# A composite convolution split into two phases, its weights placed by DMAs, and two weight packages split at another place

## The chip, the cores and the metric

The kernel runs on one core of a Trainium2 chip. The metric is the device time of one execution in microseconds (us), lower is better. All arithmetic that matters is in fp32: each product of fp32 numbers is made as three products of the engine's faster fp32r form (high·high, high·low, low·high), so every weight and every input of TensorE exists as a high part and a low part.

## The reference, cut to what matters

The input is 64 samples of 32 channels by 512 positions. There are two layers of the form x = x + FFN(cond(x)). cond is a chain of four modulated convolutions of kernel size 3 (same, up, same, down), whose weights depend on the sample:

```python
for i, typ in enumerate(('same', 'upsample', 'same', 'downsample')):
    s = style @ mod_w[i].T + mod_b[i]
    weight = SCALE * w * s[:, None, :, None]
    demod = rsqrt(sum(weight * weight, axis=(2, 3)) + EPS)
    out = conv(out, weight * demod) + b          # up and down with a blur

# FFN of layer 0: 2048 rows of 512
scores = sigmoid(x @ gate_w.T) + bias; the 4 best of 16 experts, weights normed
out = sum over the 4 of cw * (silu(x @ Wg) * (x @ Wu)) @ Wd + shared expert
# FFN of layer 1
result = x @ W_base + b_base + the 2 best of 8 low-rank experts
```

## The kernel before

**Names.** Four samples of 32 channels are 128 rows, a group g; there are 16 groups (NG) and 8 pairs of groups (NB), and a loop iteration i treats groups 2i and 2i+1. c is the layer.

**The composite kernel.** The four convolutions of a sample are one linear map, folded by the kernel into 9 taps (K0) of 32x32. TensorE makes them backwards with stages a3, a2 (`back2`), a1 (`back1`), a0 (`back0`); after each, ScalarE writes the high part (`a0_high`) and VectorE the low part (`a0_low`). In layer 0 the four samples' blocks go straight to the diagonal of `kernel0` (the tile `composite`, 128x128 for each tap, double-buffered by g % 2), in 4 ScalarE operations (L533) and 4 VectorE operations (L580) for a group. In layer 1 all taps are made ahead, compactly, into `kernels1`, and `place_kernel` (L549, ScalarE) copies them onto the diagonal.

**The application.** `apply` is 9 taps x 3 products = 27 matmuls of 512 columns (L639) into `bank[u]`; the input rows are `xin`, split high (`x_high`) and low (`x_low`) from `xrow`, which SyncE (SP) loads. `conv_rows` scales the bank into `crow`; the three positions at each end are made apart (`edges`). `turn_rows` turns `crow` (8 matmuls of 128 columns), the turned rows are split into `xT` for the gate (`gate`, L657 and L658), and `keep_crow` stores `crow` as tokens. `ranks` are the small matmuls that number the tokens for their experts.

**The expert part.** GpSimd (POOL) scatters each group's tokens to their places in `sorted_x` (`scatters(i)`: load `prow`, 8 indirect DMAs), and fills the rest with 16 indirect DMAs of zeros (`pads`, L1869). It also loads 18 packages of weights (`load_pack`) and splits them high and low (`split_pack`, in halves). Package 0 is the shared expert's, packages 1 to 16 the experts'. Packages 0 to 2 are split during the convolution of layer 0, in quarters, between its scatters. The 16 shared tiles run first (the shared stage), then 80 expert tiles, for which SP loads `tin` from `sorted_x` once all scatters and pads have landed.

**Layer 1.** `combine` sums the expert rows on VectorE into `csum`, SP stores them as `x_rows` (`keep_x1`) and loads them again as `xrow` (`load_x1`), then the convolution, the base product (12-matmul pieces of L639), the low-rank experts and the result (`yo`) follow.

**What sets the order.** Every engine runs its list in the order of the source; semaphores join them. SP and POOL each hold one such list, in which a DMA that waits holds back the DMAs behind it.

## Time and profile before

| what | value |
|---|---|
| three runs | 1075.36, 1077.68, 1078.84 us; median 1077.68 |
| the profiled execution | 1079.13 us, of which the span is 1077.3 |
| mean granted TensorE clock | 0.951 of full speed |
| busy | PE 977.1, VectorE (DVE) 483.5, ScalarE (ACT) 386.7, POOL 412.6 us |
| DMA | 160.96 MB, 67179 packets |

A stage is a stretch of the span. In the rows of the section below PE is TensorE's matmuls, PEld its weight loads, SPq, ACTq and POOLq DMA issues by those engines. A row of a timeline begins with its start and its length in us; in brackets stands how long the engine was idle ahead of it and what ended that. The line numbers are those of the kernel before.

### The profile page before, as it was taken

The page shows a single profiled execution, that of the slowest core. Times are in us where ns is not written, and L with a number is a line of the kernel's source. Part 1 is how long each engine was busy: PE and PEld are TensorE (multiplying, and loading weights), DVE is VectorE, ACT ScalarE, POOL GpSimd, SP SyncE. Part 2 cuts the span into 40 slices and gives each one's busy share as a digit, 9 for nine tenths or more (in the row PEclk, how much of TensorE's full clock was granted, in tenths as well). Part 3 has the DMA queues.
Part 4 walks back from the last instruction along what each step waited for, and adds up shares of the span by engine and source line. Part 5 has one row for each costly group of instructions (what it writes and reads, how often), then busy time and mean ns, then how long its engine had stood idle before and what let it go on. Part 6 is the DMA issues. An engine that isn't in the chain of part 4 may idle for free.

```text
span 1077.3 us, 16888 instructions
## 1 busy us (share of the span) xinstructions
PE 977.1 (91%) x4926; PEld 809.9 (75%) x4927; DVE 483.5 (45%) x1305; ACT 386.7 (36%) x831; POOL 412.6 (38%) x340
## 2 busy tenths in 40 slices
PE   6899998988998999999799999999687988789997
PEld 6778887877776777777577777777587767668886
DVE  6735666534462423232232232322298655354455
ACT  3334343322333333333233333333245332325331
POOL 4312365556582233084996600000357524400010
PEclk9889999987999999999899999999799888889999
DMA  6501345456874454556565333333457624521121
GB/s 158 179 30 40 109 146 215 160 216 243 293 244 156 158 158 115 157 178 213 196 217 175 97 115 99 107 107 117 130 186 238 221 108 166 195 78 60 59 78 58
DMA packets 67179, 160.96 MB, mean 149 GB/s; under 512 B 12736, under 2 KB 12736, under 8 KB 64448
## 3 DMA queue, kind: packets, MB, share of 16 engines
q1 hardware_dynamic: 37920, 64.69, 20.9%
q0 software_dynamic: 15392, 70.56, 18.8%
q10 hardware_dynamic: 13824, 25.17, 6.1%
q8 instruction: 23, 0.38, 0.1%
q14 instruction: 20, 0.16, 0.1%
HBM read 100.55 MB, written 59.83 MB: 149 GB/s over the span
## 4 chain that ended last, share of the span: by engine, by line
PE 73%; DVE 15%; DMA 3%; ACT 3%; issue 2%; POOL 2%; SPq 1%; ACTq 0%; POOLq 0%; DVEq 0%
PE bank L639 55%; PE bank L649 5%; PE bank L1096 4%; DVE csum L1642 4%; DVE A L580 2%; DVE composite L580 2%; PE bank L1114 2%; PE bank L752 2%; PE bank L657 1%; DMA x_rows<-csum 1%; POOL pack L1798 1%; DMA xrow<-x_rows 1%; ACT composite L533 1%; PE bank L703 1%; PE bank L658 1%
## 5 line engine op out<-in xcount | busy, mean ns | idle before, releaser
L639 PE MATMUL bank<-pack,xT 128*128 (+1 forms) x1344 | 366.2, 413 | 16.9 <-DVE yo L1714 7.6
L639 PEld LDWEIGHTS bank<-pack,xT 128*128 128x128 f32 x1344 | 243.5, 192 | 63.6 <-issue 9.9
L639 PE MATMUL bank<-xin,composite 128*128 128x512 f32 x864 | 218.2, 411 | 13.2 <-DVE composite L580 13.2
L639 PEld LDWEIGHTS bank<-xin,composite 128*128 128x128 f32 x864 | 168.3, 197 | 53.6 <-DVE composite L580 15.2
L639 PE MATMUL bank<-pack,zT 128*128 (+1 forms) x576 | 151.7, 399 | 7.0 <-DVE zT L1587 6.8
L1582 DVE TENSOR_TENSOR xT<-bank,xT 128x512 fp32r<-128x512 f32 x96 | 66.3, 692 | 190.3 <-ACT xT L877 188.0
L639 PEld LDWEIGHTS bank<-pack,zT 128*128 128x128 f32 x576 | 105.8, 189 | 37.7 <-issue 9.3
L649 PE MATMUL bank<-A,back_taps 128*128 128x224 f32 (+2 forms) x720 | 110.3, 314 | 22.7 <-DVE A L580 16.8
L649 PEld LDWEIGHTS bank<-A,back_taps 128*128 128x128 f32 x720 | 103.7, 207 | 26.6 <-DVE A L580 15.3
L567 ACT ACTIVATE crow<-bank,beta,scl 128x506 f32<-128x506 f32 x32 | 24.8, 775 | 220.3 <-PE bank L639 156.3
L1795 POOL CAST pack<-rawp 128x1552 fp32r<-128x1552 f32 (+1 forms) x32 | 40.9, 1277 | 152.0 <-DVE xin L624 59.6
L892 ACT ACTIVATE ty<-bank 128x512 f32<-128x512 f32 x96 | 57.4, 598 | 109.6 <-PE bank L639 109.6
L1798 POOL TENSOR_TENSOR pack<-rawp,pack 128x1552 fp32r<-128x1552 f32 (+1 forms) x32 | 93.2, 2912 | 3.5
L1911 POOL DMA_INDIRECT gath<-tile_y,yslot x64 | 66.3, 1036 | 71.3 <-DVE csum L1642 48.6
L1592 DVE TENSOR_TENSOR z<-bank,sg 128x256 f32<-128x256 f32 x96 | 40.8, 425 | 90.3 <-ACT sg L887 90.3
L1848 POOL DMA_INDIRECT sorted_x<-prow,slot x64 | 62.1, 970 | 48.5 <-DMA prow<-token_x 31.4
L1889 POOL TENSOR_TENSOR csum<-csum,gath 128x512 f32<-128x512 f32 x16 | 20.7, 1295 | 142.5 <-DMA gath<-token_y 142.4
L887 ACT ACTIVATE sg<-bank 128x256 f32<-128x256 f32 x96 | 36.9, 385 | 101.6 <-PE bank L639 101.6
L877 ACT ACTIVATE xT<-bank 128x512 fp32r<-128x512 f32 x96 | 57.1, 596 | 42.5 <-ACT ty L892 37.5
L1894 POOL TENSOR_TENSOR res<-res,bb 128x512 f32<-128x512 f32 x16 | 20.2, 1283 | 119.0 <-DMA res<-x_rows 119.0
L1587 DVE TENSOR_TENSOR zT<-bank,zT 128x256 fp32r<-128x256 f32 x96 | 40.4, 421 | 46.1 <-ACT zT L882 46.1
L1096 PE MATMUL bank<-con,tin 128*128 128x128 f32 x384 | 60.2, 281 | 0.2 <-issue 0.2
(286 smaller groups left out, 1134.2 us busy)
## 6 DMA issues: line engine op xcount, KB each, us to landing
tin<-sorted_x SPq DMA_DIRECT2D x80, 256.0 KB, 3.1
tile_y<-ty ACTq DMA_DIRECT2D x80, 256.0 KB, 3.5
rawp<-in_packs POOLq DMA_DIRECT2D x13, 1552.0 KB, 7.7
raw<-in_packs POOLq DMA_DIRECT2D x5, 1552.0 KB, 8.7
xrow<-in_x SPq DMA_DIRECT2D x16, 256.0 KB, 2.6
token_x<-crow SPq DMA_DIRECT2D x16, 256.0 KB, 2.2
prow<-token_x POOLq DMA_DIRECT2D x16, 256.0 KB, 3.4
tin<-token_x SPq DMA_DIRECT2D x16, 256.0 KB, 3.2
```

Of the source, the lines that this page charges most:

```text
L580: return dve.scalar_tensor_tensor(out=dst, in0=src, scalar=scale, in1=high.bitcast(F), op0=MUL, op1=SUB)
L639: mm = pe.matmul(dst, lhs(p), rhs(q), start=start and k == 0, stop=stop and k == n - 1)
L649: mm = pe.matmul(dst, lhs(p), rhs(q), start=k == 0, stop=k == n - 1, skip_group_check=True)
L877: act.activation(xT[:, u, 0, :, :].rearrange("p c t -> p (c t)"), bank[6 + u][:, :], ACT.Copy)\
L892: act.activation(ty[:, u, :], bank[4 + u][:, :], ACT.Copy).then_inc(s_ty, 1)
L1096: mm = pe.transpose(bank[6 + u][:, j * P:(j + 1) * P], tin[:, u, j * P:(j + 1) * P], ident)
L1582: tt(xT[:, u, 1, :, :].rearrange("p c t -> p (c t)"), bank[6 + u][:, :], xT[:, u, 0, :, :].rearrange("p c t -> p (c t)").bitcast(F), SUB). ...
L1642: ins = dve.scalar_tensor_tensor(out=csum[:, u, :], in0=gath[:, u, k, :], scalar=wnow[:, u, k:k + 1], in1=csum[:, u, :], op0=MUL, op1=ADD)
L1795: pool.tensor_copy(pack[:, place(m), 0, cols], raws[RAW[m]][:, cols]).then_inc(s_pk_hi, 1)
L1798: ins = pool.tensor_tensor(pack[:, place(m), 1, cols], raws[RAW[m]][:, cols], pack[:, place(m), 0, cols].bitcast(F), SUB)
L1848: pool.indirect_dma_start(out=xs, out_offset=bass.IndirectOffsetOnAxis(ap=slot[:, g, k:k + 1], axis=0), in_=prow[:, u, :], in_offset=None) ...
L1911: pool.indirect_dma_start(out=gath[:, u, k, :], out_offset=None, in_=ys, in_offset=bass.IndirectOffsetOnAxis(ap=yslot[:, g, k:k + 1], axis ...
```

## The change

1. **Two phases.** The partitions of `xin` and `kernel0` are now (phase of the position, sample of a pair, channel): a position is even or odd, and a group is two pairs of samples. `apply` is 2 pairs x 5 steps x 3 products = 30 matmuls of 256 columns. The weights' high and low parts are interleaved in memory and each is read with a step of two elements.
2. **Placing.** In both layers the taps are made compactly, in one ScalarE and one VectorE operation for a group, and brought to `kernel0` by 8 DMAs for a group (32 partitions x 5 x 128 elements, 160 pieces of 512 B each, together 640 KB). In layer 0 SP issues them for even groups and ScalarE for odd ones; in layer 1 SP for all.
3. **Rows.** `xrow` comes in two DMAs (one for a phase), in layer 0 into a single buffer. `conv_rows` is 7 operations instead of 2, the split of `xT` 2 instead of 1, `keep_crow` 4 DMAs instead of 1. `out_scales` (16 small ScalarE operations) brings scale and bias into the new order of partitions, once for each layer; the second time stands ahead of the first shared tile.
4. **Order.** TensorE's list in the loop of layer 0 now has `back1` ahead of `turn_rows`, the first `back0` ahead of the second `apply`, and `ranks` last.
5. **Row order of the weights.** A package is loaded by 5 DMAs instead of 1 (4 of 64 partitions x 2 x 512 elements, and the rest).
6. **GpSimd.** Packages 1 and 2 are no longer split in quarters during the convolution, but in halves after `load_pack(4)`, ahead of the last `scatters`.

```diff
+        def taps_of(c, g, part):
+            return compact(c, g)[:, PART2 + part:PART2 + K0 * PART2:2]
+        def place_kernel(eng, c, g):
+            u = g % 2
+            if g > 1:
+                eng.wait_ge(s_conv[c], g - 1)
+            else:
+                eng.wait_ge(s_blank, 1 + c)
+            hold(eng, s_a0, NG * c + g + 1)
+            for pair in range(2):
+                for b in range(2):
+                    src = compact(c, g)[(2 * pair + b) * C:(2 * pair + b + 1) * C, :]
+                    for q in range(2):
+                        first = (1 - q) * PART2
+                        eng.dma_start(kernel0[64 * q + C * b:64 * q + C * b + C, u, pair, :, b, :].bitcast(F),
+                                      src[:, first:first + STEPS5 * 2 * PART2]
+                                      .rearrange("p (d n) -> p d n", d=STEPS5).bitcast(F))\
+                           .then_inc(s_placed[c][u], 16)
...
+            def both_phases(dst, rows, loaded):
+                for q in range(2):
+                    sp.dma_start(dst[64 * q:64 * q + 64, :, 0:L - q], rows.rearrange("(a p) l -> p a l", a=2)[:, :, q:L])\
+                      .then_inc(loaded, 16)
...
+            load_x(1)
+            load_x(2)
             for u in range(2):
-                load_x(2 + u)
+                place_kernel(sp, 0, u)
             sp.wait_ge(s_fw[1], 1)
             sp.dma_start(fw1d, fw[1][:, :, :].rearrange("p k n -> p (k n)")).then_inc(s_fw_out, 16)
             for i in range(NB):
                 for u in range(2):
+                    if 2 * i + 3 + u < NG:
+                        load_x(2 * i + 3 + u)
                     keep_crow(2 * i + u)
-                    if 2 * i + 4 + u < NG:
-                        load_x(2 * i + 4 + u)
+                    if i + 1 < NB and u == 0:
+                        place_kernel(sp, 0, 2 * i + 2)
...
                 if g < 2:
                     load_x1(g)
+                    place_kernel(sp, 1, g)
             for i in range(NB + 2):
                 for u in range(2):
                     if 2 * i + 2 + u < NG:
                         load_x1(2 * i + 2 + u)
+                if i + 1 < NB:
+                    place_kernel(sp, 1, 2 * i + 2)
                 for g in SUMS.get(i, ()):
                     summed(g)
                 for u in range(2):
...
                 for u in range(2):
                     if 0 <= 2 * i - 4 + u < NG:
                         store_out(2 * i - 4 + u)
+                if i + 1 < NB:
+                    place_kernel(sp, 1, 2 * i + 3)
...
+        def a0_high(act, c, g):
+            act.wait_ge(s_p0, c * NG + g + 1)
+            if c == 0 and g > 1:
+                act.wait_ge(s_placed[0][g % 2], 128 * (g // 2))
+            act.activation(taps_of(c, g, 0), bank[4 + g % 2][:, 0:K0 * C], ACT.Copy,
+                           scale=mod_s[:, c, 0, g:g + 1]).then_inc(s_a0h, 1)
...
+        def out_scales(act, c):
+            for pair in range(2):
+                for b in range(2):
+                    rows = slice((2 * pair + b) * C, (2 * pair + b + 1) * C)
+                    for p in range(2):
+                        to = slice((2 * b + p) * C, (2 * b + p + 1) * C)
+                        act.activation(out_scale[to, c, 0, pair, :], scl[rows, c, 3, :], ACT.Copy)
+                        ins = act.activation(out_scale[to, c, 1, pair, :], beta[rows, c, :], ACT.Copy)
+            ins.then_inc(s_vec[c], 1)
+            act.wait_ge(s_vec[c], 1)
...
-            act.activation(crow[:, u, 3:L - 3], bank[u][:, 3:L - 3], ACT.Identity,
-                           scale=scl[:, c, 3, g:g + 1], bias=beta[:, c, g:g + 1])
-            act.activation(both_ends(crow, u, 3), edges[:, c, :, :, g], ACT.Copy).then_inc(s_crow[c], 1)
+            halves = crow[:, u, :].rearrange("p (a t) -> p a t", a=2)
+            for pair in range(2):
+                ins = act.activation(halves[:, pair, 1:PH - 1], bank[u][:, pair * PH + 1:(pair + 1) * PH - 1], ACT.Identity,
+                                     scale=out_scale[:, c, 0, pair, g:g + 1], bias=out_scale[:, c, 1, pair, g:g + 1])
+            ins.then_inc(s_inner[c], 1)
+            act.activation(halves[:, :, 0:PH:PH - 1], edges_p[:, c, 0::2, :, g].rearrange("p e a -> p a e"), ACT.Copy)
+            act.wait_ge(s_inner[c], g + 1)
+            for b in range(2):
+                for p, at_ in ((0, 1), (1, PH - 2)):
+                    rows = slice((2 * b + p) * C, (2 * b + p + 1) * C)
+                    ins = act.activation(halves[rows, :, at_], edges_p[rows, c, 1, :, g], ACT.Copy)
+            ins.then_inc(s_crow[c], 1)
...
-            products(pe, bank[u][:, :],
-                     [(lambda p, n=n: kernel0[:, u, p, n, :], lambda q, n=n: xin[:, u, q, 2 * REACH - n:2 * REACH - n + L])
-                      for n in range(K0)]).then_inc(s_conv[c], 1)
+            for pair in range(2):
+                mm = products(pe, bank[u][:, pair * PH:(pair + 1) * PH],
+                              [(lambda p, d=d: kernel0[:, u, pair, d, :, :].rearrange("k b n -> k (b n)")[:, p::2],
+                                lambda q, d=d: xin[:, u, q, pair, 2 * REACH - d:2 * REACH - d + PH])
+                               for d in range(STEPS5)])
+            mm.then_inc(s_conv[c], 1)
...
+                if n < NB:
+                    if i > 2:
+                        pe.wait_ge(s_ranked, i - 2)
+                    back1(pe, n)
                 if i > 1:
-                    ranks(i - 2, 3, (224, 480))
+                    pe.wait_ge(s_logit, i - 1)
                 if i > 0:
                     for u in range(2):
                         turn_rows(pe, 0, 2 * i - 2 + u)
                 if n < NB:
-                    if i > 1:
-                        pe.wait_ge(s_ranked, i - 1)
-                    back1(pe, n)
+                    back0(pe, 2 * n)
                 apply(pe, 0, 2 * i + 1)
                 if i > 0:
                     gate(i - 1)
                 if n < NB:
-                    for u in range(2):
-                        back0(pe, 2 * n + u)
-            ranks(NB - 2, 3, (224, 480))
+                    back0(pe, 2 * n + 1)
+                if i > 1:
+                    ranks(i - 2, 3, (224, 480))
+            pe.wait_ge(s_logit, NB - 1)
             for u in range(2):
                 turn_rows(pe, 0, NG - 2 + u)
+            pe.wait_ge(s_ranked, NB - 2)
+            ranks(NB - 2, 3, (224, 480))
             gate(NB - 1, LAST)
...
             def load_pack(m):
-                pool.dma_start(raws[RAW[m]], whole(m)).then_inc(s_raw[RAW[m]], 16)
+                to, sections = raws[RAW[m]], [(0, L)]
+                if m == NPACK - 1:
+                    sections.append((HC * L, NA))
+                end = 0
+                for at_, n in sections:
+                    end = at_ + HC * n
+                    of = a["packs"][m, :, at_:end].rearrange("p (j n) -> p j n", n=n)
+                    for p in range(2):
+                        for v in range(2):
+                            pool.dma_start(to[64 * v:64 * v + 64, at_ + 2 * p * n:at_ + (2 * p + 2) * n]
+                                           .rearrange("r (h n) -> r h n", n=n), of[p::2, v::2, :]).then_inc(s_raw[RAW[m]], 16)
+                pool.dma_start(to[:, end:PACK], a["packs"][m, :, end:PACK]).then_inc(s_raw[RAW[m]], 16)
...
             load_pack(4)
+            for m in range(EARLY_PACKS, 3):
+                split_pack(m)
+                load_pack((2, 5, 3)[m])
             scatters(NB - 1)
```

How the lists of the engines change, at the three places that matter below. TensorE in one iteration of the loop of layer 0: before (`A` and `back_taps` are `back2`, `back1` and `back0`; `xin,composite` is `apply`; `con,crow` the turning),

```order
L649 MATMUL bank<-A_57,back_taps_50 128x2x192 x9
L639 MATMUL bank<-xin,composite 128x512 x27
...
L703 MATMUL bank<-con,crow 128x128 x8
L649 MATMUL bank<-A_52,back_taps_50 128x2x128 x18
L639 MATMUL bank<-xin,composite 128x512 x27
...
L649 MATMUL bank<-A_53,back_taps_50 128x224 x18
```

and of the change (the five rows with 128x16 are `ranks`):

```order
L723 MATMUL bank<-A_57,back_taps_50 128x2x192 x9
L713 MATMUL bank<-xin,composite 128x256 x30
L723 MATMUL bank<-A_52,back_taps_50 128x2x128 x18
L781 MATMUL bank<-con,crow 128x128 x8
L723 MATMUL bank<-A_53,back_taps_50 128x224 x9
L713 MATMUL bank<-xin,composite 128x256 x30
...
L723 MATMUL bank<-A_53,back_taps_50 128x224 x9
L1114 MATMUL bank<-picked,con 128x16
L1117 MATMUL bank<-before,con 128x16
```

Each `apply` has half the columns in nearly as many matmuls, and half of `back0` (9 of 18) has moved between the turning and the second `apply`.

POOL from the end of the convolution to the expert tiles: before (`raw` and `rawp` are the buffers that packages are loaded to, `prow` a group's tokens),

```order
L1848 DMA sorted_x<-prow,slot 34816x512 x8
L1791 DMA raw_56<-in_packs 128x3104
L1842 DMA prow<-token_x 128x512 x2
L1848 DMA sorted_x<-prow,slot 34816x512 x8
L1866 MEMSET zero 128x512
L1869 DMA sorted_x<-zero,padi 34816x512 x16
L1795 CAST pack<-rawp 128x1552
```

and of the change:

```order
L1959 DMA sorted_x<-prow,slot 34816x512 x8
L1900 DMA raw_56<-in_packs 64x2x512 x4
L1902 DMA raw_56<-in_packs 128x1056
L1906 CAST pack<-rawp 128x1552
L1909 TENSOR_TENSOR pack<-rawp,pack 128x1552
...
L1900 DMA rawp<-in_packs 64x2x512 x4
L1902 DMA rawp<-in_packs 128x1056
L1953 DMA prow<-token_x 128x512 x2
L1959 DMA sorted_x<-prow,slot 34816x512 x8
L1980 MEMSET zero 128x512
L1983 DMA sorted_x<-zero,padi 34816x512 x16
```

Two packages are split and two more loaded between `load_pack(4)` and the load of `prow` for the last scatters; the rows left out are the second split.

SP in one iteration of layer 1: before (`csum` and `gath` are loads for the combine, `res` and `out` the result's),

```order
L440 DMA x_rows<-csum 128x512
L435 DMA csum<-in_x 128x512
L436 DMA gath<-token_y 128x512
L451 DMA res<-x_rows 128x512 x2
L455 DMA out<-yo 128x512 x2
L446 DMA xrow<-x_rows 128x512 x2
```

and of the change:

```order
L503 DMA x_rows<-csum 128x512
L498 DMA csum<-in_x 128x512
L499 DMA gath<-token_y 128x512
L514 DMA res<-x_rows 128x512 x2
L518 DMA out<-yo 128x512 x2
L402 DMA composite<-kernels1a 32x5x128 x8
L419 DMA xrow<-x_rows 64x2x512
L419 DMA xrow<-x_rows 64x2x511
L419 DMA xrow_b<-x_rows 64x2x512
L419 DMA xrow_b<-x_rows 64x2x511
L402 DMA composite<-kernels1a 32x5x128 x8
```

The 8 placements of an odd group now stand ahead of the next iteration's `xrow`, and those of an even group behind it.

## Rows read from the trace of the kernel before

**Rows 1.** Stages: stretch, length, each engine's busy time, granted clock, DMA share, GB/s.
```profile
58.00:243.30 185.30, 170.20 (x958) 146.59 (x956) 96.03 (x272) 72.50 (x161) 79.04 (x78) 0.97 0.38 134
243.30:346.00 102.70, 91.76 (x444) 74.28 (x444) 46.68 (x133) 33.76 (x70) 54.81 (x53) 0.93 0.70 238
838.50:959.40 120.90, 100.53 (x469) 83.52 (x469) 63.74 (x194) 38.64 (x80) 45.60 (x41) 0.88 0.43 149
959.40:1077.30 117.90, 111.44 (x542) 92.01 (x542) 55.21 (x192) 36.42 (x86) 15.23 (x12) 0.96 0.22 74
```
**Rows 2.** The page's costliest groups: all applications of both layers (busy, mean ns, idle before).
```profile
L639 PE MATMUL bank<-xin,composite 128*128 128x512 f32 x864 | 218.2, 411 | 13.2 <-DVE composite L580 13.2
```
**Rows 3.** Timeline of one iteration of layer 0's loop.
```profile
126.96 6.57 PE L639 MATMUL bank<-xin,composite 128*128 128x512 f32 x27 [1.65 <-DVE composite L580]
...
127.49 0.84 ACT L514 ACTIVATE A<-bank,scl 128x256 fp32r<-128x256 f32 x2
...
135.46 2.43 PE L649 MATMUL bank<-A,back_taps 128*128 128x256 f32 x18
...
135.82 0.20 ACT L569 ACTIVATE crow<-edges 128x6 f32<-128x6 f32 x1
...
136.05 0.34 SPq L387 DMA_DIRECT2D token_x<-crow  x1
...
137.73 6.44 PE L639 MATMUL bank<-xin,composite 128*128 128x512 f32 x27
...
146.99 4.05 ACT L533 ACTIVATE composite<-bank,mod_s 32x288 fp32r<-32x288 f32 x8 [0.45 <-PE bank L649]
...
151.19 1.19 PE L639 MATMUL bank<-xin,composite 128*128 128x512 f32 x4 [1.66 <-DVE composite L580]
```
**Rows 4.** Timeline of TensorE at the last iteration of that loop.
```profile
225.78 9.24 PE L639 MATMUL bank<-xin,composite 128*128 128x512 f32 x27 [3.23 <-DVE composite L580]
```
**Rows 5.** Timeline of SP's issues in the setup.
```profile
4.49 6.82 SPq L374 DMA_DIRECT2D x_ends<-in_x  x2
```
**Rows 6.** DMA issues by group: KB each, median us from issue to landing.
```profile
tin<-sorted_x SPq DMA_DIRECT2D x80, 256.0 KB, 3.1
...
xrow<-in_x SPq DMA_DIRECT2D x16, 256.0 KB, 2.6
...
xrow<-x_rows SPq DMA_DIRECT2D x16, 256.0 KB, 4.7
```
**Rows 7.** Timeline of the shared stage: POOL, SP and TensorE.
```profile
271.37 0.58 POOL L1791 DMA_DIRECT2D raw<-in_packs  x1
...
282.32 1.00 POOL L1848 DMA_INDIRECT sorted_x<-prow,slot  x1 [7.34 <-DMA prow<-token_x]
...
293.03 0.97 POOL L1869 DMA_INDIRECT sorted_x<-zero,padi  x1 [0.28 <-POOL zero L1866]
...
313.10 1.49 POOL L1795 CAST pack<-rawp 128x1552 fp32r<-128x1552 f32 x1
...
330.24 4.25 SPq L403 DMA_DIRECT2D tin<-sorted_x  x2
...
346.23 1.03 PE L1096 MATMUL bank<-con,tin 128*128 128x128 f32 x8
```
**Rows 8.** Timeline of the expert tiles: two splits back to back, and TensorE's wait.
```profile
510.58 1.48 POOL L1795 CAST pack<-raw 128x1552 fp32r<-128x1552 f32 x1 [15.41 <-PE bank L639]
...
521.12 0.55 POOL L1791 DMA_DIRECT2D raw<-in_packs  x1 [0.30 <-POOL pack L1798]
...
532.36 2.92 PE L639 MATMUL bank<-pack,xT 128*128 x6 [6.02 <-POOL pack L1798]
```
**Rows 9.** The chain that ended last, within layer 1's convolution, in order of time.
```profile
926.52 7.59 DMA xrow<-x_rows
...
935.41 0.69 DVE yo L1714
936.15 5.49 PE bank L639 x12
```

263 lines of the change are left out of this document (142 added, 121 removed).

## The prediction

> **What bounds the kernel now.** I read the stages first [rows 1]: TensorE is busy for 170 of the 185 us of layer 0's convolution loop, 92 of 103 in the shared stage, 111 of 118 late in layer 1, and least, 101 of 121, early in layer 1. So TensorE's work is the time in most places, and the groups of the page say how much of it the change touches: the applications, 864 matmuls, are busy for 218 us [rows 2]. Then a timeline of one iteration of the loop [rows 3], for what stands between two applications: it repeats after 151.19 − 126.96 = 24.2 us, of which the two applications take 6.57 + 6.44, and before the first TensorE waits 1.65 us for VectorE's part of the composite kernel, since 8 block operations of 0.5 us on ScalarE and as many on VectorE stand behind `back0`. Then the chain of waits in early layer 1 [rows 9]: it goes through the load of `xrow` (7.59 us) and `yo`, not through the applications. A step that shortens applications therefore pays in the loop and late in layer 1, hardly early in layer 1.
>
> **Layer 0's loop: −46 us.** An application becomes 30 matmuls of 256 columns. The trace has 18 of that size in `back1`, each with its own weights, in 2.43 us [rows 3]: 0.135 each, tail included. Half of a 512-column one is 6.57 / 27 / 2 = 0.122. So 30 take 3.65 to 4.05 us; I take 3.8 instead of 6.5, and two save 5.4. The wait of 1.65 us for the block operations is gone as such, for the taps now take one operation of 0.5 us on each engine. The period without new waits is 24.2 − 5.4 − 1.65 = 17.2 us.
>
> The new wait is for the placement. From the end of `back0` it takes 1.2 us (two operations of 0.5 and their hand-overs), 8 issues of 0.34 each [rows 3] = 2.7, and a landing of 2.6 us as `xrow` has it in this stage, or 4.7 as under load [rows 6]: 6.5 to 8.6 us. (The number of pieces adds nothing: `x_ends` issues 4096 in 6.82 us [rows 5], so 1280 need 2.1, less than the issues.) What covers it for an even group: the second application (3.8), and the work between it and the next iteration (151.19 − 137.73 − 6.44 = 7.0, less the wait, 5.4); of that half of `back0` has gone ahead and `ranks` come in, of about 1 us each. So 9 us of cover. For an odd group ScalarE issues the DMAs behind two splits, of which one pair takes 0.84 [rows 3], together some 1.6: 8.1 to 10.2 us, against `ranks` and `back2` (2 to 2.6 of the 5.4), the first application, and the work between the two (137.73 − 126.96 − 6.57 = 4.2 [rows 3]): 10 to 10.6. Both are on the edge, so I put 0.8 us of waiting on an iteration. 24.2 − 18.0 = 6.2 us, times 185.3 / 24.2 = 7.65 iterations: 47, less 1 for the filling of the first. If nothing waits it is −53; with 3.5 us of waits in each it is −27. The further operations for rows, edges and `crow` (5 small ones of 0.2 us for a group [rows 3]) lie on ScalarE, busy for 72 of 185 us, and cost nothing while TensorE has 17 us of work in an iteration; without that cover they are 2 us in each.
>
> **Between the loop and the shared tiles: +2.** `out_scales` for layer 1 stands on ScalarE between the last gate and the split of the first shared tile: 16 operations of 0.1 to 0.2 us, 1.6 to 3.2.
>
> **The shared stage on GpSimd: +5.** Before, POOL issues `load_pack(4)` at 271.37, waits for `prow` until 282.32, scatters, begins its 16 pads at 293.03 and is through at 313.10 [rows 7]. SP issues the first expert tiles at 330.24 and TensorE turns them at 346.23; with a landing of 3.1 [rows 6] the issue could come at 343, and the pads, if they land as late after their issue, had landed at 316. So there are 27 us of slack. Now two splits of 10.5 us (510.58 to 521.12 [rows 8]) stand in between, and three package loads of 5 issues instead of one of 1, at 0.58 each: 2.9 × 3 − 0.6 = 8.1. That delays the pads by 29 us, to 316 + 29 = 345, and the first tile to 348; as scatters(6) itself may end 2 us later against the end of the faster loop, 350. That is 2 to 4 us later than 346.2, and a pause of TensorE is followed by slow matmuls: after an idle 3.23 us an application took 9.24 instead of 6.57 [rows 4]. Together +5. Bounds: 0, if the chain of POOL is as far along as before; +15, if the two newly issued packages, of 1.5 MB each, hold the load of `prow` up once more as `load_pack(4)` did (7.34 us).
>
> **The expert tiles: +2.4.** Where two splits follow each other TensorE waits 6.02 us for the second [rows 8]; between them stands one load, now 5 × 0.56 instead of 0.55, so 2.2 us more, once. Elsewhere POOL waits for TensorE and the extra issues are hidden.
>
> **Layer 1: −4, from two parts.** Late, TensorE bounds: the stage is five iterations in 117.9 us [rows 1], 23.6 each, and two applications save 5.4, so 18.2. But SP's order now chains the end of an odd application → 8 placements (2.7) → `xrow` (4 issues, 1.4, landing 3.1 to 7.6 [rows 9]) → high and low part (0.65 and 0.7) → result and `yo` (0.7) → base product (5.5) → application (3.8): 18.5 to 23 us. At 20.8 it lets through 2.8 us in each of 5 iterations, −14. Early, the chain of rows 9 runs through `xrow`, and placements ahead of it lengthen it by 2.7 plus 0.6 for what their 640 KB take from it (an estimate: `xrow` lands 2.1 us later here than in layer 0 [rows 6], and I take about a quarter of that): 3.3 us in each of 3 iterations, +10. Bounds: −16 (nothing lost early, 3 us gained in each late iteration), +12 (the late gain lost too). In the stage before, kernel making on TensorE is untouched, and one operation replaces `place_kernel`'s four on ScalarE: 0. The setup has more small DMAs on SP behind `x_ends`, whose 4096 pieces occupy SP for 6.82 us [rows 5]; they are not first needed there: 0, within −2 to +3.
>
> **Sum.** −46 + 2 + 5 + 2.4 − 4 = −40.6. The profiled execution took 1079.1 us (1077.3 of span), 1.4 above the median of the runs, so 1038.5 by it, and I say 1039.
>
> **Rivals.** (a) *The weights' step of two elements halves the weight load.* No row has strided weights. At half rate a matmul takes 0.22 to 0.25 us, an application 6.6 to 7.5, no less than now. Then the loop gives back only its wait (−1.65 + 0.8, 7 us over all), while GpSimd, `out_scales`, the expert wait and early layer 1 cost 2 + 5 + 2.4 + 12: +14, 1093, slower. It decides from 0.2 us for a matmul on. Nothing in the trace speaks for or against. The Trainium skill (SBUF — State Buffer, Door 1: The DMA port swizzle, the note on cachelines) says that up to 4 fp32 may be strode over within a 16-byte line at full bandwidth; by it the step costs nothing, which no run shown here bears out yet.
>
> (b) *The placements land late.* Eight DMAs at a time, while GpSimd scatters and packages load; if each group's placement is 2 to 3 us beyond its cover, the application after that pause runs at the lower of TensorE's two levels, 1.2 GHz instead of 2.4, as in rows 4 (9.24 against 6.57; for the shorter one 1.5 us more). 3.5 us in an iteration gives −27 instead of −46: 1058; 5 us gives 1070. For it: `xrow` takes 4.7 us under load [rows 6]. Against it: at the rate of rows 5 the pieces are through before the last issue. Its extreme is that the eight run wholly behind each other: 8 × 2.6 = 21 us for a placement, and with the application between two of them an iteration of 25, no gain, +6 in the loop and 1090 with the other terms. The Trainium skill (DMA: Bandwidth & Descriptors, rules for kernel authors) says that two transfers to disjoint partition halves serialize, since they share the same DMA engines, and these eight are such pieces. Rows 5 do not bear it out as a landing for each, as the two transfers there are issued without a pause between them.
>
> (c) *Costs of the two serial lists, POOL's and SP's, at their upper bounds* (+15 instead of +5, or +12 instead of −4): 1049 to 1055.
>
> (d) *Everything is covered*: −53 in the loop, −16 in layer 1, 0 in the shared stage: 1079 − 53 + 2 + 2 − 16 = 1014; half of it, 1025.
>
> **Chances.** The forecast's case (1028 to 1048) 0.48, (c) 0.15, (b) 0.2, of which 0.03 without a gain, (d) 0.08, (a) 0.09. About 0.3% (3 us) is what a measurement of this kernel can tell from no change. Faster: 0.48 + 0.15 + 0.17 + 0.08 = 0.88, less 0.04 for (b) and (c) together: 0.84; the same 0.05; slower 0.11. The range leaves out (a), the worst of (b) and the best of (d): 1018 to 1068.
>
> **What would show it.** Right: applications of 3.7 to 4.0 us with x30, iterations of 17 to 19.5 us in the loop, which ends at about 196; waits for `composite<-kernels0` DMAs under 1.5 us; pads ending 28 to 32 us later against the end of the loop; the wait at the second split near 8.4 us; late iterations of layer 1 some 3 us shorter, early ones up to 5 longer, with DMA `composite` or `xrow` as the releaser of ScalarE. Wrong: applications above 5 us (a); TensorE waiting over 2 us for `composite` in most iterations and a granted clock well under 0.97 in the loop (b); a gap of over 10 us ahead of the first expert tile (c); a loop above 165 us or below 130.

## The result and the profile after

The changed kernel takes 1090.43 us (median of 4 runs, 1089.07 to 1092.13), the kernel before 1076.52 beside it (1071.53 to 1078.84): a ratio of 1.0136 [1.0096, 1.0177], slower by 14 us where 1039 was predicted. The profiled execution took 1092.13 us, its span is 1090.3, its mean granted clock 0.902. Here and below medians are of all executions of a kernel, and ratios to the kernel before leave out executions more than 1.5% above the fastest of the same kernel.

The stages of the changed kernel that answer to [rows 1], with the same columns:

```profile
58.40:215.40 157.00, 131.60 (x995) 127.48 (x993) 63.55 (x237) 67.43 (x207) 59.98 (x65) 0.92 0.80 231
215.40:332.40 117.00, 96.67 (x457) 77.38 (x456) 55.96 (x142) 36.89 (x93) 85.19 (x78) 0.89 0.72 231
...
831.00:982.50 151.50, 85.85 (x494) 77.94 (x493) 66.66 (x225) 26.65 (x94) 46.71 (x44) 0.74 0.60 168
982.50:1090.30 107.80, 91.20 (x566) 81.03 (x566) 54.49 (x210) 30.07 (x112) 15.22 (x12) 0.94 0.49 135
```

Compare each length with TensorE's busy time behind it: layer 0's loop fell from 185 to 157 us and has 25 us without TensorE (15 before), and early in layer 1 TensorE is busy for only 86 of 151.5 us (101 of 121 before), at a granted clock of 0.74 (0.88 before). For comparison between kernels I cut all traces at the same events: *loop* from the first layer-0 application to the end of the last, *shared* from there to the first expert tile's turning, *expert* to its last matmul, *kernels* to layer 1's first application, *layer 1* to TensorE's last operation (in brackets: up to the turning of the fourth iteration, and from there). In us, one profiled execution each:

| kernel | loop | shared | expert | kernels | layer 1 (early + late) | span |
|---|---|---|---|---|---|---|
| before | 185.1 | 103.0 | 410.4 | 81.9 | 235.6 (121.0 + 114.6) | 1077.3 |
| after | 157.0 | 117.0 | 412.0 | 86.6 | 256.0 (151.5 + 104.5) | 1090.3 |
| after − before | −28.1 | +14.0 | +1.6 | +4.7 | +20.4 (+30.5 − 10.1) | +13.0 |

With 0.3 us of the setup the terms give the 13.0. Two executions of layer 1 with the same code there (e3, e6 below) took 249.3 and 253.5: up to 7 us of such a figure is scatter. The stage *kernels* scatters as much: five executions with the same code there (e8, e9, e11, e12, e13) took 78.6 to 87.2.

The page's group of all applications, which answers to [rows 2], and its groups of placements (KB each, median us from issue to landing):

```profile
L713 PE MATMUL bank<-xin,composite 128*128 128x256 f32 x960 | 137.6, 307 | 16.0 <-DMA composite<-kernels 14.8
...
composite<-kernels SPq DMA_DIRECT2D x72, 80.0 KB, 2.5
...
composite<-kernels1a SPq DMA_DIRECT2D x64, 80.0 KB, 5.4
composite<-kernels1b SPq DMA_DIRECT2D x64, 80.0 KB, 3.4
```

Applications cost 138 us instead of 218, a saving of 80, and no application waits for VectorE any more; the waits are now for placements. One iteration of the loop, as [rows 3] showed it:

```profile
122.57 3.77 PE L713 MATMUL bank<-xin,composite 128*128 128x256 f32 x30
...
124.42 4.09 ACTq L402 DMA_DIRECT2D composite<-kernels  x6
...
128.62 0.67 ACT L611 ACTIVATE xin<-xrow 128x512 fp32r<-128x512 f32 x1 [4.32 <-issue]
129.20 0.77 ACT L588 ACTIVATE A<-bank,scl 128x224 fp32r<-128x224 f32 x2
...
130.51 1.26 PE L723 MATMUL bank<-A,back_taps 128*128 128x224 f32 x9 [1.15 <-DVE A L662]
131.67 3.90 PE L713 MATMUL bank<-xin,composite 128*128 128x256 f32 x30
131.79 1.21 ACT L656 ACTIVATE xT<-bank 128x256 fp32r<-128x256 f32 x4
133.03 0.52 ACT L597 ACTIVATE kernels<-bank,mod_s 128x288 fp32r<-128x288 f32 x1
...
134.38 5.86 SPq L402 DMA_DIRECT2D composite<-kernels  x8
...
142.63 3.88 PE L713 MATMUL bank<-xin,composite 128*128 128x256 f32 x30 [1.58 <-DMA composite<-kernels]
```

The last row is the next iteration's first application, 20.1 us after the first row. Eight issues take 5.86 us on SP; on ScalarE (two of the eight stand ahead of the row shown) the input's split and `back0`'s operand, 128.62 and 129.20, can only begin behind them, and then TensorE waits for `back0`'s operand.

In the shared stage, VectorE, POOL and TensorE, rows in order of time:

```profile
225.26 0.18 DVE L1522 TENSOR_TENSOR before<-before,picked 128x16 f32<-128x16 f32 x1
...
250.16 3.51 POOL L1909 TENSOR_TENSOR pack<-rawp,pack 128x1552 fp32r<-128x1552 f32 x1
251.35 2.36 DVE L1519 TENSOR_TENSOR before<-before,picked 128x16 f32<-128x16 f32 x1
253.74 1.51 DVE L1520 TENSOR_TENSOR hot<-hot,rank 128x128 f32<-128x128 f32 x1
255.24 3.45 POOL L1909 TENSOR_TENSOR pack<-rawp,pack 128x1552 fp32r<-128x1552 f32 x1
255.28 3.44 DVE L1522 TENSOR_TENSOR before<-before,picked 128x16 f32<-128x16 f32 x1
...
260.30 2.93 PE L713 MATMUL bank<-pack,zT 128*128 128x512 f32 x6 [5.67 <-DVE zT L1686]
...
314.56 1.49 POOL L1906 CAST pack<-rawp 128x1552 fp32r<-128x1552 f32 x1
317.54 17.90 SPq L466 DMA_DIRECT2D tin<-sorted_x  x4
```

The same small VectorE operation takes 0.18 us at 225.26 and 3.44 at 255.28, where it ends at 258.72, within 0.04 us of GpSimd's subtraction (258.69); so does the one at 251.35 (253.71 and 253.67). Behind them wait the shared tiles' own operations and TensorE (5.67 us). The last two rows: POOL has issued its pads and goes on to the next split at 314.56, 99 us after the end of the loop (before: 313.10 [rows 7], 70 us after it). All scatters and pads have landed by 317.54, when SP issues the first expert tiles; TensorE turns them at 332.4, when the shared tiles are done.

Early in layer 1, on the chain that ended last ([rows 9] before):

```profile
897.37 5.57 DMA x_rows<-csum
...
904.86 0.59 SPq L402
...
910.60 0.62 SPq L419
911.26 7.14 DMA xrow<-x_rows
918.42 0.67 ACT xin L611
```

Eight placements stand on the chain itself, 5.74 us from 904.86 to 910.60, between the landing of the summed rows and the issue of their load.

### The profile page after: what moved, and what is told of

It reads as the page before. It is cut to its first block, busy times and chain, and to the rows that moved or that the text cites. A ratio compares the mean times of both kernels' runs of the same rounds, so it can differ in the third digit from the quotient of the medians.

```text
span 1090.3 us, 17649 instructions
## 1 busy us (share of the span) xinstructions
PE 909.9 (83%) x5022; PEld 778.9 (71%) x5023; DVE 459.3 (42%) x1335; ACT 361.2 (33%) x943; POOL 457.2 (42%) x408
## 4 chain that ended last, share of the span: by engine, by line
PE 50%; DVE 10%; DMA 9%; SPq 4%; POOL 3%; issue 2%; ACT 2%; ACTq 1%; DVEq 0%; POOLq 0%
PE bank L713 41%; PE bank L1191 4%; DMA xrow<-x_rows 4%; DVE csum L1741 3%; DMA x_rows<-csum 3%; SPq L402 3%; PE bank L1209 2%; PE bank L723 1%; POOL pack L1909 1%; DMA gath<-tile_y,yslot 1%; PE bank L831 1%; POOL gath L2025 1%; POOL pack L1906 1%; DMA composite<-kernels 1%; PE bank L731 0%
## 5 line engine op out<-in xcount | busy, mean ns | idle before, releaser
L713 PE MATMUL bank<-pack,xT 128*128 (+1 forms) x1344 | 371.8, 418 | 44.5 <-DVE yo L1813 31.4
L713 PEld LDWEIGHTS bank<-pack,xT 128*128 128x128 f32 x1344 | 247.3, 195 | 93.2 <-DVE yo L1813 32.2
L713 PE MATMUL bank<-pack,zT 128*128 (+1 forms) x576 | 153.4, 402 | 15.0 <-DVE zT L1686 14.8
L713 PE MATMUL bank<-xin,composite 128*128 128x256 f32 x960 | 137.6, 307 | 16.0 <-DMA composite<-kernels 14.8
L713 PEld LDWEIGHTS bank<-xin,composite 128*128 128x128 f32 x960 | 133.0, 218 | 19.2 <-DMA composite<-kernels 17.0
L723 PE MATMUL bank<-A,back_taps 128*128 128x224 f32 (+2 forms) x720 | 114.7, 319 | 36.3 <-DVE A L662 33.0
L723 PEld LDWEIGHTS bank<-A,back_taps 128*128 128x128 f32 x720 | 106.6, 211 | 40.4 <-DVE A L662 31.9
L696 DVE TENSOR_TENSOR xin<-xrow,xin 128x512 fp32r<-128x512 f32 x24 | 16.6, 693 | 132.4 <-ACT xin L611 132.4
L634 ACT ACTIVATE crow<-bank,out_scale 128x254 f32<-128x254 f32 x64 | 32.5, 559 | 111.0 <-PE bank L713 88.7
## 6 DMA issues: line engine op xcount, KB each, us to landing
tin<-sorted_x SPq DMA_DIRECT2D x80, 256.0 KB, 3.1
tile_y<-ty ACTq DMA_DIRECT2D x80, 256.0 KB, 3.6
rawp<-in_packs POOLq DMA_DIRECT2D x53, 256.0 KB, 5.3
raw<-in_packs POOLq DMA_DIRECT2D x20, 256.0 KB, 6.0
```

The source lines that it names most:

```text
L713: mm = pe.matmul(dst, lhs(p), rhs(q), start=start and k == 0, stop=stop and k == n - 1)
L723: mm = pe.matmul(dst, lhs(p), rhs(q), start=k == 0, stop=k == n - 1, skip_group_check=True)
```

## The experiments

**e1: layer 1's second placement moved behind the next rows' loads on SP.**

```diff
                         load_x1(2 * i + 2 + u)
+                if 0 < i < NB:
+                    place_kernel(sp, 1, 2 * i + 1)
                 if i + 1 < NB:
                     place_kernel(sp, 1, 2 * i + 2)
...
-                if i + 1 < NB:
-                    place_kernel(sp, 1, 2 * i + 3)
```

> The changed kernel with one edit: in layer 1 the 8 placements of an odd group stand behind the next iteration's loads of xrow in SP's list instead of ahead of them. Theory A (SP's list is the loss of layer 1: 5.6 us of placement issues stand on the chain between the stored rows and xrow, in at least three early iterations, and shift the late ones too): layer 1 from its first application, 259 us in the changed kernel, becomes 238 to 248, the whole 1068 to 1080. Rival B (the placements' 640 KB and 1280 pieces for a group slow whatever DMA runs beside them, wherever they are issued): layer 1 changes by less than 5 us, the whole stays at 1085 to 1091.

1080.31 us, 1.0027 [1.0007, 1.0048] to before; layer 1 240.1 (137.6 + 102.4), 15.9 less than after. The placements are gone from the chain, but the load is not faster:

```profile
902.27 0.62 SPq L419
902.94 10.53 DMA xrow<-x_rows
```

**e2: no placements in layer 1 beyond groups 0 and 1**, so the later groups are convolved with those kernels.

```diff
-                if i + 1 < NB:
-                    place_kernel(sp, 1, 2 * i + 2)
...
-            pe.wait_ge(s_placed[c][u], 128 * (g // 2 + 1))
+            pe.wait_ge(s_placed[c][u], 128 * (g // 2 + 1) if c == 0 else 128)
```

> The changed kernel with the placements of layer 1 left out for all groups but 0 and 1, so that later groups are convolved with the kernels of these two; all else is as it was. It prices all that the placements cost in layer 1, issue and traffic together. Theory A and rival B both: layer 1 from its first application becomes 225 to 238 us instead of 259, the whole 1057 to 1070; if e1_l1_x_first comes within 5 us of it, the order of issue was the cost, if it stays at the changed kernel's time while this one falls, it is traffic. Rival C (the longer row operations on ScalarE and VectorE, or the two-phase loads, are the loss): it falls by less than 8 us.

1079.29 us in one run; layer 1 238.3 (140.8 + 97.5), 1.8 less than e1. As far as the scatter lets it be told, what placements cost there is their place on SP, not their traffic. Layer 1 keeps 20 us more, early, than in the kernel before.

**e3: packages 1 and 2 split during the convolution again**, as before the change.

```diff
-            EARLY_PACKS, PIECES = 1, 4
+            EARLY_PACKS, PIECES = 3, 4
```

> The changed kernel with packages 1 and 2 split in quarters during the convolution of layer 0 again. Theory: the shared stage lost 14 us, since GpSimd's splits there slow VectorE operations that run beside them and TensorE waits for these; it becomes 104 to 109 us instead of 117, and the loop of layer 0 (157 us) keeps its length within 3 us, since GpSimd waits there for slots: the whole 1078 to 1083. Rival: the splits take the same from VectorE in the loop, which has become shorter and has less room: the loop grows by 8 to 15 us and the whole stays within 3 us of 1090.

1095.75 us, 1.0148 [1.0104, 1.0193]: the loop takes 171.3 (+14.3) and the shared stage 111.0 (−6.0). The size that the rival gave for the loop came, though the waits of TensorE that grew there are those for placements (27.1 us instead of 14.8), while those for VectorE's part of `back0`'s operand fell (6.0 instead of 10.4); why the placements come later was not followed. Moving the splits is not what cost the kernel its time. In the shared stage 8.0 of the 14.0 us stay although no split stands beside the ranking any more: TensorE is busy for 97.0 us as in after (92.0 before), at a granted clock of 0.88, and the first tile still waits 3.02 us.

**e4: the kernel before with that move alone.**

```diff
-            EARLY_PACKS, PIECES = 3, 4
+            EARLY_PACKS, PIECES = 1, 4
...
             load_pack(4)
+            for m in range(EARLY_PACKS, 3):
+                split_pack(m)
+                load_pack((2, 5, 3)[m])
             scatters(NB - 1)
```

> The kernel before with GpSimd's part of the change alone: packages 1 and 2 split in halves after the load of package 4, in the shared stage (packages still loaded by one DMA each). Theory: the shared stage grows by 6 to 12 us (slow VectorE operations beside the splits, and the pads later by 22 us against a slack of 27), and the loop of layer 0 shrinks by 0 to 2: 1082 to 1088. Rival (slack takes it all): 1075 to 1079.

1083.98 us, 1.0042 [1.002, 1.0065]: loop −4.7, shared +7.2 (5.2 of it are waits of TensorE). In the kernel before the move gives little and costs more.

**e5: e1 with each group's rows loaded once**, by one DMA of 64 partitions, and split in two operations of 64 partitions for each part.

```diff
-                for q in range(2):
-                    sp.dma_start(dst[64 * q:64 * q + 64, :, 0:L - q], rows.rearrange("(a p) l -> p a l", a=2)[:, :, q:L])\
-                      .then_inc(loaded, 16)
+                u = g % 2
+                sp.dma_start(xrow[64 * u:64 * u + 64, :, :], rows.rearrange("(a p) l -> p a l", a=2)).then_inc(loaded[u], 16)
```

> e1_l1_x_first with one more edit, in both layers: a group's rows are loaded once, by one DMA of 64 partitions (256 KB) into that half of xrow which its parity names, and both phases are taken from there by two operations of 64 partitions each on ScalarE and on VectorE; before, two DMAs brought every row twice (512 KB), in layer 0 into a single buffer. Theory D (the doubled loads are what the early iterations of layer 1 still lose, as xrow lands after 6.7 to 10.6 us there, and what holds ScalarE for 9 us in iteration 2 of the loop of layer 0): layer 1 from its first application becomes 226 to 234 us instead of 240, the loop of layer 0 148 to 154 instead of 157 to 160, the whole 1060 to 1070. Rival E (the landing is late by the traffic of gathers and stores beside it, not by the second copy): under 4 us in each of the two stages, or worse by the two added operations (1.4 us for a group): 1076 to 1086.

1081.87 us, 1.0021 [0.998, 1.0063]. The loop stays at 157.0; layer 1 is 5 us shorter early and 7 longer late than e1's, within scatter. Less the two added operations, the doubled load is not a cost of the loop.

**e6: no placements in layer 0 beyond groups 0 and 1** (later groups use those kernels).

```diff
-                    if i + 1 < NB and u == 0:
-                        place_kernel(sp, 0, 2 * i + 2)
...
-                if 0 < i < NB:
-                    place_kernel(act, 0, 2 * i + 1)
```

> The changed kernel with the placements of layer 0 left out for all groups but 0 and 1, so that later groups are convolved with the kernels of these two. It prices the wait for placements in the loop. If the issue of 5.2 us (forecast 2.7) and the landing are what keeps an iteration at 20 us, the loop becomes 140 to 147 us instead of 157, with iterations near 18. Rival F (the new order: the wait of the first back0 for VectorE's part of a1, 1.0 to 2.8 us, and the single buffer of xrow): the loop stays above 150.

1060.69 us in one run. Its loop:

```profile
62.00:188.80 126.80, 121.78 (x994) 119.86 (x994) 63.57 (x237) 68.21 (x207) 56.93 (x60) 1.00 0.66 203
```

126.8 us, so the placements, their issues and their traffic together, cost 30.2 of after's 157.0. Against after's row: TensorE's idle time falls from 25.4 to 5.0 us, and the same work takes it 121.8 instead of 131.6, at a granted clock of 1.00 (2.4 GHz throughout) instead of 0.92. Two thirds of the cost are the waits, one third the lower clock that went with them.

**e7: e1 with one operation instead of four in `conv_rows`' ends and 2 instead of 8 copies of the edges**; the end positions are then not sorted by phase.

```diff
-            for b in range(2):
-                for p, at_ in ((0, 1), (1, PH - 2)):
-                    rows = slice((2 * b + p) * C, (2 * b + p + 1) * C)
-                    ins = act.activation(halves[rows, :, at_], edges_p[rows, c, 1, :, g], ACT.Copy)
-            ins.then_inc(s_crow[c], 1)
+            act.activation(halves[:, :, 1], edges_p[:, c, 1, :, g], ACT.Copy).then_inc(s_crow[c], 1)
```

> e1_l1_x_first with fewer small operations on the ends of the rows, in both layers: 1 instead of 4 in conv_rows on ScalarE, 2 instead of 8 copies of edges on VectorE; positions near the middle of a row are then not what they should be. If these operations stand on the chain, TensorE's wait ahead of the turning falls from 1.33 to about 0.7 us in each late iteration of layer 1, and that for the copied edges from 8.8 to about 7: layer 1 from its first application 232 to 237 us instead of 240. If ScalarE and VectorE have room, under 2 us.

1072.4 us in one run; layer 1 232.0 (135.8 + 96.2), 8.1 less than e1, of which 6.2 late. There the operations that were to "cost nothing" stand between application and turning, whose wait falls from 1.33 us in after (first row) to 0.69 (second row):

```profile
1006.56 0.66 PE L781 MATMUL bank<-con,crow 128*128 128x128 f32 x4 [1.33 <-ACT crow L642]
...
992.29 0.66 PE L777 MATMUL bank<-con,crow 128*128 128x128 f32 x4 [0.69 <-ACT crow L639]
```

**e8: e5, with layer 1's first two placements issued by ScalarE, and `out_scales` of layer 1 in the loop's first iteration.**

```diff
-                    place_kernel(sp, 1, g)
...
+                if i == 0:
+                    act.wait_ge(s_bias_step, 8)
+                    out_scales(act, 1)
...
-            out_scales(act, 1)
...
+                if k in (NB - 2, NB - 1):
+                    place_kernel(act, 1, k - NB + 2)
```

> e5_x_once with two more edits: the placements of groups 0 and 1 of layer 1 are issued by ScalarE at the end of the stage in which the kernels of layer 1 are made, not by SP between the stores and loads of the sums (there each held the next store of sums for 5.5 us); and out_scales for layer 1 stands in the first iteration of the loop of layer 0, not ahead of the first shared tile. Theory: the stage in which kernels are made becomes 82 to 85 us instead of 87 to 89, the shared stage 2 to 3 us shorter: 5 to 9 us less than e5_x_once, 1053 to 1064, faster than the kernel before. Rival: a step that was hidden elsewhere becomes the bound, and it is within 3 us of e5_x_once.

1076.72 us, 1.0000 [0.9965, 1.0034]. The kernels stage falls by 5.2 against e5, to 82.1. The shared stage stays at 117.3: `out_scales` no longer holds up the first tile, whose wait falls from 3.02 to 0.56 us, but the two later ones, 6.06 and 3.22 in e5, are 3.25 and 6.88:

```profile
276.59 2.93 PE L714 MATMUL bank<-pack,zT 128*128 128x512 f32 x6 [6.88 <-DVE zT L1691]
```

**e9: e8 with layer 0's placement by operations**, 4 on ScalarE and 4 on VectorE for a group, instead of DMAs.

```diff
-                    place_kernel(act, 0, 2 * i + 1)
+                    copy_kernel(act, 0, 2 * i + 1)
...
+                if 0 < i < NB:
+                    copy_kernel(dve, 1, 2 * i + 1)
```

> e8_four_edits with the placements of layer 0 (from group 2 on) made by ScalarE and VectorE, 4 copies of 32 partitions x 640 elements each for a group, instead of 8 DMAs. Theory (the placement's 5.2 us of issue and its landing are what the loop loses: without any placement it took 126.8 us): four copies of 0.7 us, 2.8 us on each engine side by side, replace some 8 us, and the loop becomes 130 to 142 us instead of 157; the whole 1052 to 1064, faster than both kernels. Rival: ScalarE and VectorE have no room for 5.6 us more in an iteration of 17.5, and the loop stays above 148.

1075.51 us, 0.9943 [0.9902, 0.9984]. The loop's row (VectorE and ScalarE are the third and fourth engine):

```profile
59.70:214.90 155.20, 130.44 (x994) 127.52 (x994) 119.55 (x307) 120.80 (x293) 58.83 (x62) 0.95 0.47 148
```

Both engines are busy for 120 of 155 us, and TensorE waits some 2.6 us for `back0`'s operand in an iteration. The loop is not shorter.

**e10: after without layer 1's later placements and with e7's few operations**, so it leaves out what e2 and e7 do.

```diff
-                if i + 1 < NB:
-                    place_kernel(sp, 1, 2 * i + 3)
...
+            act.activation(halves[:, :, 1], edges_p[:, c, 1, :, g], ACT.Copy).then_inc(s_crow[c], 1)
```

> The changed kernel with two things left out: the placements of layer 1 from group 2 on (as in e2_l1_no_place), and most of the small operations on the rows' ends (as in e7_few_row_ops). If these two costs make up the loss of layer 1 and add, layer 1 from its first application becomes 228 to 232 us (256 less 18 and 8), a few us below the kernel before (235.6), not the 14 below that its shorter applications alone would give late. If a third cost is hidden under them, under 224 or over 236.

1067.78 us in one run; layer 1 228.8 (135.0 + 93.8). The two costs add up, and without them layer 1 is 6.8 us shorter than before; early, 14 us more than before still stand.

**e11: e9 with the pads ahead of the splits of packages 1 and 2.**

```diff
-            for m in range(EARLY_PACKS, 3):
-                split_pack(m)
-                load_pack((2, 5, 3)[m])
             scatters(NB - 1)
...
+            for m in range(EARLY_PACKS, 3):
+                split_pack(m)
+                load_pack((2, 5, 3)[m])
             split_pack(3)
```

> e9_place_by_engines with the splits of packages 1 and 2 and the loads behind them after the pads instead of ahead of the last scatters. Theory (the shared stage loses 7 us because VectorE operations of the ranking, on which TensorE waits in the first shared tiles, run at a tenth of their speed beside GpSimd's splits): the splits then meet other VectorE operations of the tiles; if the wait moves with them, the shared stage stays at 115 to 119 us; if only the ranking is that sensitive, it becomes 108 to 112, the whole 5 to 8 us less than e9.

1076.62 us, 0.995 [0.9913, 0.9987]. The shared stage falls by 8.9 against e9, to 101.7, and with it this wait of e9 is gone. The first and third row are e9's; the second is the same operation in e11, where no split runs beside it:

```profile
263.14 3.31 DVE L1639 TENSOR_TENSOR plan<-plan,con 128x16 f32<-128x16 f32 x1
...
258.63 0.17 DVE L1639 TENSOR_TENSOR plan<-plan,con 128x16 f32<-128x16 f32 x1
...
268.98 2.93 PE L726 MATMUL bank<-pack,zT 128*128 128x512 f32 x6 [7.37 <-DVE zT L1707]
```

But the expert tiles take 10.0 us more, and it is given back. TensorE waits for packages no longer than in e9 (8.6 us in both); it has two new waits for VectorE, of 3.17 and 3.25 us, while the splits, now there, run beside other small operations of VectorE, and its busy time grows by 4.0 us, at a granted clock of 0.97 instead of 0.99. The first of the two:

```profile
338.18 2.83 PE L726 MATMUL bank<-pack,zT 128*128 x6 [3.17 <-DVE zT L1707]
```

So the wait moved with the splits, into the next stage.

**e12: e8 with all of layer 0's placements on SP.**

```diff
-                    if i + 1 < NB and u == 0:
-                        place_kernel(sp, 0, 2 * i + 2)
+                    if i + 1 < NB:
+                        place_kernel(sp, 0, 2 * i + 2 + u)
```

> e8_four_edits with the placements of odd groups of layer 0 issued by SP, behind the store of the group's rows, instead of by ScalarE. Theory G (the loop loses by what stands behind the issues on ScalarE: for 5.2 us in each iteration no high part is made, and TensorE waits for a1): the loop becomes 143 to 150 us instead of 157, the whole 1062 to 1070, and the waits of back0 for VectorE's part of a1 fall to 0.5 us as they were without placements. Rival H (the placement's latency itself, 5.2 us of issue and a landing, counted from the kernel's last part, whoever issues it; two of them on one queue, 10.4 us, with x and token DMAs behind): the loop stays at 155 to 165.

1082.49 us, 1.0058 [1.0033, 1.0083]. In the profiled execution, at 1073.16 us the fastest of ten, the loop takes 155.8: the waits for `back0`'s operand fall to 0.49 us, but those for placements are 0.2 to 5.3 and sum to 15.6 (9.1 in e8). TensorE is idle for 20.8 us of the loop (25.4 in after), and the same work takes it 135.0 us instead of 131.6:

```profile
61.00:216.80 155.80, 135.00 (x994) 131.30 (x994) 73.74 (x251) 80.28 (x237) 59.65 (x64) 0.91 0.71 210
```

**e13: e8 with each placement of layer 0 half on SP and half on ScalarE.**

```diff
+                        place_kernel(sp, 0, 2 * i + 2 + u, (0,))
...
-                    place_kernel(act, 0, 2 * i + 1)
+                    place_kernel(act, 0, 2 * i + 1, (1,))
```

> e8_four_edits with each placement of layer 0 (from group 2 on) issued in halves by two queues at once, 4 DMAs by SP and 4 by ScalarE, instead of 8 by one of them. The traffic is the same, the issue of one placement lasts 2.6 us instead of 5.2. Theory H (the loop loses by the latency of a placement, from the last part of the kernel to its landing, of which the issue is the larger part): the loop becomes 140 to 150 us instead of 157 and the whole 1062 to 1072. Rival I (the DMA engines, busy for 0.80 of the loop against 0.66 without placements, are the limit, or ScalarE's holds, which sum to the same 5.2 us in an iteration): 154 to 160.

1071.79 us, 0.9927 [0.9893, 0.9961]: the median lies below both kernels', but not by the mechanism expected. Its loop, 156.1, is no shorter than e8's (156.6); the difference in its trace lies in the shared stage (111.0 instead of 117.3) and the kernels stage (78.6 instead of 82.1), which the edit doesn't touch. In the shared stage TensorE waits once for VectorE beside the splits, 7.39 us, instead of twice (3.25 and 6.88 in e8); 78.6 is the lowest of the five executions with the same kernels stage. That part of the gain is luck as far as is known.

## Why the prediction was wrong

Its terms against what the stages measured: loop −46, got −28; `out_scales` and shared stage +2 and +5, got +14; expert tiles +2.4, got +1.6; layer 1 with the stage ahead of it −4, got +25 (4.7 + 20.4). With the setup's +0.3 they make +13 instead of −40.6. That the total, 1090, is also the one given for rival (b)'s extreme, and near rival (a)'s, is chance: neither of the two happened.

**Applications: right.** 3.77 to 3.90 us for 30 matmuls, 3.8 forecast; behind four waits of 1.8 to 4.0 us in the loop it was 5.13 to 6.17. Rival (a) is out. The Trainium skill's note on cachelines (SBUF — State Buffer, Door 1) is borne out by these rows: with a step of two elements a matmul takes 0.126 to 0.130 us, no more than the 0.122 to 0.135 worked out from weights without a step.

**The loop: the failed step is the price of the placements, 0.8 us of waiting in an iteration.** The forecast set a latency of 6.5 to 8.6 us against a cover of some 9, and in the latency the term "8 issues of 0.34 each" is wrong. In its place e6 shows 30.2 us in the loop for the placements, some 4 in an iteration. I took the price of an issue from a single DMA of 128 rows [rows 3]; a placement's, 32 partitions of 5 pieces, cost 0.60 to 0.65 (median of 59 on SP and of 56 on ScalarE):

```profile
L402 SPq DMA_DIRECT2D composite<-kernels x59: 588/605/1472, 57.7 to 200.4; - x59
L402 ACTq DMA_DIRECT2D composite<-kernels x56: 592/645/1816, 74.6 to 205.8; - x56
...
DMA to landing us min/median/max: 2.1/2.5/3.9
```

For an even group, from `back0`'s end at 131.8 to the application at 142.6 it is 10.9 us instead of 6.5 to 8.6: 2.6 us to the first issue (1.2 forecast; `xT`'s split stands ahead on ScalarE), 5.9 of issues (2.7 forecast), 2.4 of landing (2.6 to 4.7 forecast). For an odd group the issues hold ScalarE, and what is queued behind them, the split of the next input and `back0`'s operand, comes late; I had priced the DMAs' landing and not what stands behind them. The iterations last 20.8 us on average, (204.1 − 58.4) / 7, instead of 18.0. Without placements they last 16.9 by the same measure (17.2 forecast) and the loop saves 58.3 (53 forecast): the rest of the term was right. The size that came is rival (b)'s first case, −27, though not by a late landing. Its extreme did not come: the eight pieces land 2.4 us after their last issue, not one landing each behind another. For these pieces the trace does not bear out the Trainium skill's rule on disjoint halves (DMA: Bandwidth & Descriptors, rules for kernel authors) as I applied it there.

How to take the 30 us out is not settled: e9, e12 and e13 move the placements to other engines or queues, and each loop stays at 155 to 156 us, as each has another late operand. It is therefore not shown that the price of an issue alone makes the loss: in e13 a group's placement takes only four issues on each of two queues, and the loop is no shorter (ScalarE still holds eight in an iteration). Nor is the part of the traffic known, as e6 leaves out issues and traffic together.

**The shared stage: a danger seen at the wrong place.** I forecast pads 29 us later and TensorE waiting for the first expert tile. The pads came as late as that (99 us after the loop instead of 70), but TensorE did not wait for them, as the shared tiles themselves took longer. `out_scales` delayed the first tile by some 2.5 us (3.02 to 0.56 in e8; forecast +2). The term put at nothing without a reason is what a split does to VectorE: its small operations are stopped by GpSimd's splits, which were moved beside the ranking of the last tokens and the planning. e4 shows it in the kernel before (+7.2), e3, which moves the splits back, takes 6.0 of the 14.0 us off, and e11, where the splits move away from these operations, gives 8.9 us back there. The 5 us or so that are left are TensorE's busy time (96.7 us instead of 92.0, at a clock of 0.89 instead of 0.93; 1.1 of it are `ranks` that the new order puts behind the last application); what lowers the clock was not separated. The prediction overlooked a rule of the Trainium skill that speaks against this move (SBUF — State Buffer, Who interferes with whom): a VectorE operation with two inputs in SBUF and a GpSimd operation that reads SBUF exclude each other for the whole instruction. The trace agrees to 0.04 us (258.72 and 258.69), and e11's 0.17 us without a split beside it does too.

**The expert tiles: right.** The wait for the second split, 6.02 us [rows 8], was to become 8.4:

```profile
520.87 2.92 PE L713 MATMUL bank<-pack,xT 128*128 x6 [8.19 <-POOL pack L1909]
```

**Layer 1: late −10 (−14 forecast), early +30 (+10 forecast, with +12 for the whole of layer 1 as its bound).** (By its own terms the best case was −15, 5 times 3 us, and not −16; nothing hangs on it.) Three parts were shown. The placements ahead of the load on SP: 16 us (e1; 9 and 13 if it is measured from e3 and e6), again with 0.34 for an issue of 0.60 to 0.65, and with both `xrow` and the next rows' stores behind them. The small operations for rows and edges: 8 us (e7 against e1; e10 against e2 gives 9.5); "cost nothing" was argued for the loop and carried over to layer 1, where ScalarE and VectorE are on the chain. In the stage ahead, forecast at 0, the first two placements stand on SP ahead of stores of `x_rows`:

```profile
778.91 5.44 SPq L402 DMA_DIRECT2D composite<-kernels1a  x8
784.39 0.59 SPq L503 DMA_DIRECT2D x_rows<-csum  x1
```

With them on ScalarE the stage takes 83.1 us on average (five executions, 78.6 to 87.2) instead of 88.0 (eight, 84.8 to 90.1; 81.9 before). What stays open is some 14 us early in layer 1 that also stand in e10, without these costs. On the chains of e1, e2, e5 and e10 `xrow` lands in 5.9 to 10.6 us, against 3.1 to 7.6 before, and in e10 two of these landings are 3.0 us longer each than their counterparts (6.13 and 10.54 against 3.13 and 7.59); e5 shows that it isn't the doubled load alone, and why it is slower was not found.

## What to carry to other kernels

Price an issue by a row of the same shape, or by a range where there is none: in the kernel before, issues of SP's setup already took up to 0.61 us (`gbias`, at 14.36), and I took 0.34. When a queue runs in order, list what stands behind the issues before asking when their data lands: here eight issues of 0.60 to 0.65 us also held up ScalarE's next operations and SP's next loads. Before work is moved to GpSimd beside VectorE's small operations, count those that will meet it: away from the ranking (e11) the splits met others. And a wait taken away in one place (e3, e8, e11, e12) came back in another more often than not, so a single edit's worth is the change of the whole, not of its stage.

## What the runs showed of the hardware that was not expected

- A VectorE operation of 0.17 us took 2.36 and 3.44 us beside GpSimd's 128x1552 subtraction, and ended with it; an operation of the same size took 3.31 us beside a split (e9) and 0.17 without one (e11).
- The issue of a DMA took 0.34 us for 128 rows of one piece, and 0.60 to 0.65 for 32 partitions of 5 pieces of 512 bytes (on SP and on ScalarE alike) or for 64 partitions of 2 rows (on SP).
- In layer 1 the placement's DMAs, with the same shape, took 5.4 us (median) to land in the first eight groups and 3.4 in the others, in layer 0 2.5.
